# A graph kernel's third pass: gathered chunks used eight batches later, three products written as one operation

## The diff under test

Three things are done. The one-hot `w_eq` and the three weight parts are multiplied by one operation of 1500 elements per partition in place of three of 500, and the layouts of `w_dh` and `w_part` put the part inside the pair of columns for it. VectorE and TensorE use the gathered chunks two steps (`VLAG`), that is eight batches, later, so that 28 steps take the chunks, the third to the thirtieth; the number of chunks in a step, `VT`, stays 7. ScalarE takes the sums of the chunks out correspondingly later.

```diff
--- before.py
+++ after.py
@@ -104,8 +104,10 @@
     VB = VD // P
     VRING = 20
     DSTEPS = ND * GB // 4
-    VT = -(-VN // DSTEPS)
-    assert V0 + DSTEPS * VT <= RSLOTS and VN >= (DSTEPS - 2) * VT
+    VLAG = 2
+    VSTEPS = DSTEPS - VLAG
+    VT = -(-VN // VSTEPS)
+    assert V0 + VSTEPS * VT <= RSLOTS and VN >= (VSTEPS - 2) * VT
     VBASE = [(V0 + n) // BLC * P + RANGE[(V0 + n) % BLC] - VD for n in range(VN)]
     VLAST = [max(n for n in range(VN) if VBASE[n] // GD <= k) for k in range(NG - ND)]
     VFIRST = [min(n for n in range(VN) if (VBASE[n] + RD - 1) // GD >= k) for k in range(NG - ND)]
@@ -295,7 +297,7 @@
 
 
         w_lo = oh_half[:, 0:2 * BW * P].rearrange("p (a g j c) -> p a g j c", a=2, j=P, c=2)
-        w_dh = oh_half[:, 2 * BW * P:2 * BW * (P + 3 * WC)].rearrange("p (a k g j c) -> p a k g j c", a=2, k=3, j=WC, c=2)
+        w_dh = oh_half[:, 2 * BW * P:2 * BW * (P + 3 * WC)].rearrange("p (a g k j c) -> p a g k j c", a=2, k=3, j=WC, c=2)
         w_eq = sb("w_eq", [P, 2, WC * BW], BF16).rearrange("p a (g j c) -> p a g j c", j=WC, c=2)
 
         h3_words = H3.rearrange("p t f -> p (t f)").bitcast(F32)
@@ -307,7 +309,7 @@
         v_ix = h3_words[:, v_end - 2 * VRING:v_end].bitcast(I32)
 
         WN = ND * GB * BW
-        w_part = h3_words[:, v_end:v_end + 3 * WN // 2].bitcast(BF16).rearrange("p (k c) -> p k c", k=3)
+        w_part = h3_words[:, v_end:v_end + 3 * WN // 2].bitcast(BF16).rearrange("p (g k c) -> p g k c", k=3, c=2)
 
         bank = [ctx.enter_context(nc.psum_tensor(f"bank{i}", [P, 512], F32))[:, :] for i in range(8)]
 
@@ -850,16 +852,16 @@
             def onehots_weighted(b, k):
 
                 c0 = b * (4 * BW) + k * BW
+                g0 = b * (2 * BW) + k * (BW // 2)
                 dve.wait_ge(s_built, b * 4 + (NBATCH + 4 + k - 1))
                 dve.wait_ge(s_oh, b * 4 + (NBATCH + k - 1))
                 v.tensor_tensor(w_eq[:, k % 2], iotas(P, BW // 2, 1, WC), pairs(keyB[:, ds(c0, BW)], WC),
                                 ALU.is_equal).then_inc(s_weq, 1)
                 v.tensor_tensor(w_lo[:, k % 2], iotas(P, BW // 2, 0, P), pairs(loB[:, ds(c0, BW)], P), ALU.is_equal)
                 dve.wait_ge(s_weq, b * 4 + (k + 1))
-                for part in range(3):
-                    last = v.tensor_tensor(w_dh[:, k % 2, part], w_eq[:, k % 2],
-                                           pairs(w_part[:, part, ds(c0, BW)], WC), ALU.mult)
-                last.then_inc(s_oh, 1)
+                shape = [P, BW // 2, 3, WC, 2]
+                v.tensor_tensor(w_dh[:, k % 2], w_eq[:, k % 2].unsqueeze(2).to_broadcast(shape),
+                                w_part[:, ds(g0, BW // 2)].unsqueeze(3).to_broadcast(shape), ALU.mult).then_inc(s_oh, 1)
 
             def general_onehots(n, q):
 
@@ -924,13 +926,13 @@
                 dve.wait_ge(s_built, NBATCH + 4)
                 dve.wait_ge(s_wr, 1)
                 dve.wait_ge(s_pdv, 2 * NT)
-                rest = ew1C[:, 0:WN]
+                rest = ew1C[:, 0:WN].rearrange("p (g c) -> p g c", c=2)
                 for k in range(2):
-                    v.tensor_copy(w_part[:, k, :], rest).then_inc(s_wpart, 1)
+                    v.tensor_copy(w_part[:, :, k, :], rest).then_inc(s_wpart, 1)
                     dve.wait_ge(s_wpart, 2 * k + 1)
-                    v.tensor_tensor(rest, rest, w_part[:, k, :], ALU.subtract).then_inc(s_wpart, 1)
+                    v.tensor_tensor(rest, rest, w_part[:, :, k, :], ALU.subtract).then_inc(s_wpart, 1)
                     dve.wait_ge(s_wpart, 2 * k + 2)
-                v.tensor_copy(w_part[:, 2, :], rest).then_inc(v_ready, 1)
+                v.tensor_copy(w_part[:, :, 2, :], rest).then_inc(v_ready, 1)
                 dve.wait_ge(v_ready, 1)
 
                 def gathered_onehots(b, half):
@@ -942,16 +944,17 @@
                     v.tensor_tensor(v_oh[:, half], v_eq, ew1R[:, ds(b * VT + (V0 - VB * BLC), VT)].unsqueeze(
                         1).to_broadcast([P, RD, VT]), ALU.mult).then_inc(v_ohs, 1)
 
-                def step(b, half):
-                    gathered_onehots(b, half)
+                def dense_step(b):
                     for k in range(4):
                         onehots_weighted(b, k)
 
-                with dve.Fori(0, DSTEPS // 2) as i:
+                for b in range(VLAG):
+                    dense_step(b)
+                with dve.Fori(0, VSTEPS // 2) as i:
                     for half in range(2):
-                        step(i * 2 + half, half)
-                if DSTEPS % 2:
-                    step(DSTEPS - 1, 0)
+                        gathered_onehots(i * 2 + half, half)
+                        dense_step(i * 2 + (half + VLAG))
+                assert VSTEPS % 2 == 0
 
             for q in range(3):
                 with dve.If(fast == 1):
@@ -1273,7 +1276,7 @@
                                 normed(((0, 1), (2, 3), (4,))[j])
 
                             for k in range(NG - ND - 1):
-                                if q == 2 and g * (GB // 4) + j == VLAST[k] // VT + 1:
+                                if q == 2 and g * (GB // 4) + j == VLAST[k] // VT + 1 + VLAG:
                                     take_gathered(k)
                         if g > 0:
                             take_agg(q, g - 1)
@@ -1446,7 +1449,7 @@
                                        start=True, stop=True)
                     else:
                         for part in range(3):
-                            mm = t_.matmul(to, w_lo[:, i % 2, w // 2, :, w % 2], w_dh[:, i % 2, part, w // 2, :, w % 2],
+                            mm = t_.matmul(to, w_lo[:, i % 2, w // 2, :, w % 2], w_dh[:, i % 2, w // 2, part, :, w % 2],
                                            start=(part == 0), stop=(part == 2))
                 mm.then_inc(s_built, 1)
 
@@ -1582,8 +1585,8 @@
                                 for hi in range(NT * max(i - 1, 0) // (GB - 1), NT * i // (GB - 1)):
                                     apply(q, g - 1, hi)
                             if q == 2:
-                                batch = g * GB + i
-                                for n in range(VT * batch // 4, min(VT * (batch + 1) // 4, VN)):
+                                batch = g * GB + i - 4 * VLAG
+                                for n in range(max(VT * batch // 4, 0), min(VT * (batch + 1) // 4, VN)):
                                     gathered(n)
                 with pe.Else():
                     general_pass(q, q)
```

## The computation

```python
def _layernorm(x): ...                     # over the 128 features, no scale

def conv(feat, W, b):                      # graph convolution
    h = (feat * out_norm[:, None]) @ W
    return segment_sum(h[src], dst) * in_norm[:, None] + b

# 3125 nodes, 103125 edges sorted by dst, 128 features, float32
h = relu(_layernorm(x))
h = relu(conv(h, W1, b1))                  # first pass
h = conv(h, W2, b2)                        # second pass
x = x + segment_sum(h[src] * edge_weight1, dst)   # third pass: the change acts here
h = relu(_layernorm(x))
x = x + relational_layer(h, src, dst, edge_type_16, ...)   # fourth stage: 16 relations and a time decay
```

## Where the time went without the edit

| what | before |
|---|---|
| time, median of 3 runs | 1900.3 us (1898.74 to 1902.3) |
| profiled execution, own time | 1905.75 us |
| profiled execution, span | 1903.7 us |
| granted TensorE clock, mean | 0.843 |
| busy over the span: TensorE products, weight loads, VectorE, ScalarE, GpSimd | 1502.9, 1113.9, 1170.6, 360.7, 1123.2 us |
| third pass in the span | about 457 to 782 us |

### Its profile

The page is one execution under the profiler, slowest core; times in us unless marked ns, Lnnn a source line. Parts: engine busy times, 40 slices in busy tenths (PEclk is TensorE's granted clock), DMA queues, the critical chain, the costliest instruction groups (busy, mean ns, idle before and its releaser), DMA issues.

```text
span 1903.7 us, 42935 instructions
## 1 busy us (share of the span) xinstructions
PE 1502.9 (79%) x16187; PEld 1113.9 (59%) x16187; DVE 1170.6 (61%) x3773; ACT 360.7 (19%) x830; POOL 1123.2 (59%) x1087
## 2 busy tenths in 40 slices
PE   3746998995888899668777888778887888878886
PEld 3633665554866677436555666556665666656654
DVE  7989995205898888534554555555555455554554
ACT  7164555000222222310010000000001000000000
POOL 1500000782777774057777777777777777777772
PEclk9977999997599999767888888887788788887887
DMA  4302200311111111023222222332222222222221
GB/s 118 99 1 95 123 2 15 152 65 50 48 47 48 47 49 28 27 82 81 79 78 79 80 78 80 80 80 80 79 79 78 80 78 80 80 79 80 80 78 35
DMA packets 65418, 133.03 MB, mean 70 GB/s; under 512 B 19891, under 2 KB 45478, under 8 KB 64055
## 3 DMA queue, kind: packets, MB, share of 16 engines
q0 software_dynamic: 47280, 99.19, 19.4%
q1 hardware_dynamic: 18052, 32.56, 4.9%
HBM read 114.44 MB, written 17.24 MB: 69 GB/s over the span
## 4 chain that ended last, share of the span: by engine, by line
PE 32%; POOL 24%; DVE 17%; issue 15%; DMA 8%; ACT 2%; DVEq 1%; POOLq 0%; SPq 0%; ACTq 0%
POOL arena L570 17%; PE bank L1640 9%; POOL H L549 7%; PE bank L1472 6%; DMA arena<-table_scratch,arena 6%; DVE oh_words L846 4%; DVE arena L1055 3%; PE bank L1660 3%; PE bank L1643 2%; PE bank L1645 2%; PE bank L1449 2%; PE bank L1476 2%; DMA H<-table_scratch,H 1%; DVE arena L698 1%; PE bank L1489 1%
## 5 line engine op out<-in xcount | busy, mean ns | idle before, releaser
L570 POOL DMA_INDIRECT arena<-table_scratch,arena x831 | 798.6, 961 | 335.0 <-issue 232.0
L1640 PE MATMUL bank<-arena 128*128 128x256 bf16 (+15 forms) x3369 | 589.7, 282 | 58.7 <-DMA arena<-table_scratch,arena 58.4
L1643 PE MATMUL bank<-arena 128*128 128x48 bf16 x2493 | 506.5, 225 | 0.0
L1640 PEld LDWEIGHTS bank<-arena 128*128 128x128 bf16 x3369 | 313.3, 110 | 141.0 <-DMA arena<-table_scratch,arena 68.2
L1030 DVE TENSOR_TENSOR arena<-arena 128x80 bf16<-128x80 bf16 (+1 forms) x342 | 86.6, 294 | 385.2 <-PE bank L1645 381.9
L1643 PEld LDWEIGHTS bank<-arena 128*128 128x128 bf16 x2493 | 278.2, 112 | 1.3
L549 POOL DMA_INDIRECT H<-table_scratch,H x196 | 211.8, 1081 | 64.9 <-issue 54.0
L1472 PE MATMUL bank<-arena,H 128*128 128x400 bf16 x1200 | 229.4, 337 | 3.0 <-DVE H L383 3.0
L1330 ACT COPY arena<-bank 128x512 f32<-128x512 f32 x98 | 59.0, 602 | 879.3 <-PE bank L1645 879.3
L1034 DVE TENSOR_SCALAR arena<-iota_h,arena 128x256 bf16<-128x256 int16 x831 | 181.5, 295 | 0.0
L1645 PE MATMUL bank<-arena 128*16 128x16 bf16 x831 | 157.1, 189 | 0.0
(11 more groups left out here) (248 smaller groups left out, 1877.1 us busy)
## 6 DMA issues: line engine op xcount, KB each, us to landing
arena<-table_scratch,arena POOLq DMA_INDIRECT x831
spill_scratch<-arena SPq DMA_DIRECT2D x4, 2500.0 KB, 7.8
arena<-spill_scratch SPq DMA_DIRECT2D x4, 2500.0 KB, 9.6
H<-table_scratch,H POOLq DMA_INDIRECT x196
table_scratch<-H SPq DMA_DIRECT2D x5, 480.0 KB, 2.9
table_scratch<-H SPq DMA_DIRECT2D x1, 1600.0 KB, 7.1
out_dram<-arena SPq DMA_DIRECT2D x24, 64.0 KB
edge_scratch<-arena SPq DMA_DIRECT2D x1, 1160.2 KB
```

Source lines behind the costliest of these rows:

```text
L570: g.indirect_dma_start(ring[:, n, :], None, table3, bass.IndirectOffsetOnAxis(ap=idxs[:, n:n + 1], axis=0)).then_inc(landed[n // RJ], 16)
L1640: t_.matmul(bank[q % 2][:, (a0 - q * QD) * R:(a1 - q * QD) * R], row, seg[:, (a0 - d0) * R:(a1 - d0) * R], start=False, stop=False, skip_g ...
L1643: t_.matmul(bank[2][:, 0:3 * P].rearrange("p (k d) -> p k d", d=P)[:, :, d0:d0 + RD], row, tim, start=False, stop=False, skip_group_check= ...
```

## Expected

GpSimd's gathers bound the pass's end: last landing about 739 us, some 10 us of closing products and rearranged waits, end put at 754 us. Saving 28 us gives 1900 - 28 = 1872 us, range 1860 to 1892 us in 8 of 10 cases.

## Timing with the edit

The kernel now needs 0.61% more time.

| kernel | median | runs | ratio to before, 95% interval |
|---|---|---|---|
| before | 1901.3 us | 1898.74 to 1902.32, n = 4 | |
| changed | 1912.9 us | 1910.15 to 1913.9, n = 4 | 1.0061 (1.0043 to 1.0078) |

The change made the kernel 11.6 us slower, where 28 us less had been forecast. The profiled execution took 1910.15 us and shows a span of 1908.1 us; its third pass ends at 789.2 us, where it ended at 781.7 us before (the end of the last product of `apply_part`). The two profiled spans are only 4.4 us apart, since the profile of before is of a slower execution than the four of the table. From the end of the pass to the end of the span it is 1118.9 to 1122.0 us in the profiles of all eight kernels of this document, so the differences arise in the third pass, to within 3 us.

What follows compares the result with a forecast made beforehand.

Steps and rivals of the forecast that it cites:

- The gathers' pace: Third pass: 196 GpSimd gathers of 1.08 us, gaps about 0.3 us, cannot end much before 736 us.
- The one product: VectorE's dense batches: drops two starts, 0.15 us a batch, 18 us in all; none counted separately, keeps VectorE from becoming the bound.
- 0.51 ns an element and 0.08 us a start: VectorE operation cost taken from the 500- and 1280-element rows, used to price the single multiplication.
- The rival that was named, half the rate per element: VectorE's wider pattern: 0.55 us more in each of 120 batches, 66 us; end at 1921 us; slower overall given 0.11.
- most of 39 us of waits for landings: TensorE in the third pass: eight batches between issue and use remove most landing waits, 28 us of the 39.
- The end of the pass: Third pass: last gather landed about 739 us, some 10 us of closing products and rearranged waits, end at 754 us.

## Afterwards

### Why the prediction was wrong

The main cause of the measured 11.6 us is that GpSimd's gathers slowed down, from 1.081 to 1.214 us each, because of the one long product that VectorE now runs beside them. With the one product of 1500 elements alone the kernel took 22.6 us more than before; with the product cut into three operations in the same layout, and the lag kept, it was back at the time of before (1902.2 us). With one pause a batch put into the changed kernel it fell by 18.5 us, to 1894.4 us, although VectorE then needs more time. That VectorE's batches, packed tighter, leave GpSimd fewer openings fits these runs; what makes an opening is not settled.

- **The gathers' pace was taken as fixed, and that step failed.** The prediction let the 196 gathers end near 736 us, as before, since the change touches none of them. They ended near 765 us. A gather takes 0.94 us while VectorE stands still; in the changed kernel 57 of the 196 took 1.5 us or more, up to 1.68 us, where 3 did before. Two of them, of 1.61 us each, ended about 0.05 us after the long product had handed over to VectorE's next operation.
- **The one product was counted as harmless or better, and that step failed, too.** Its price was right: 0.93 us for 1500 elements, no halved rate, and 0.14 us less per dense batch, where 0.15 us had been worked out. (The 0.51 ns an element and 0.08 us a start behind that do not come out of the mean durations that the prediction names, which give 0.52 ns and 0.15 us; they come out of the times from one start to the next, 0.33 and 0.73 us.) But VectorE did not set the end, and the one product alone raised the mean gather from 1.081 to 1.197 us. The rival that was named, half the rate per element, did not come; its 0.55 us a batch was too small for what it said, as 0.51 ns more for each of 1500 elements, less the 0.15 us, are about 0.61 us.
- **The lag was to take most of 39 us of waits for landings away; in the changed kernel they were 41 us.** It put eight batches of VectorE's work without a pause at the very time when GpSimd starts. In the changed kernel 23 gathers were under way or done by 500 us, for 28 with the one product alone and 29 before. With the lag alone the first copy of 20 indices took 14.5 us, and the kernel was as fast as before (ratio 1.0009, 0.9996 to 1.0023). With the one product in place the lag did save 11 us (1923.6 against 1912.9 us).
- **The end of the pass was put too early, even without the slower gathers.** The prediction let the pass end at 754 us, 15 us after the last landing. With the lag alone and a pause the last gather was issued at 738.1 us, as early as before, and TensorE waited for no landing at all; yet the pass ended at 772.6 us, 9 us earlier than before and not 28, as TensorE waited 48.2 us for VectorE in place of the landings. From its last wait for a landing TensorE had 55 us of work before the change and 60 us after it, since the last 14 batches hold the products of the last group, and with the lag more of the chunks.

The Trainium skill, SBUF — State Buffer, section "Who interferes with whom", says that a VectorE instruction with two inputs in SBUF contends with a GpSimd instruction that reads SBUF. The trace agrees for the copy of the indices in part: it took 14.5 us beside unbroken products and comparisons with the lag alone, but 0.38 us beside three products in the kernel before. The same section reports that `tensor_tensor`, the operation of these products, was not seen to stall a DMA that GpSimd issues; here the one product did slow such DMAs, 1.61 us for 0.94, and the measurement decides.

It stays open why the first copy found no opening for seven batches beside three products (14.5 us, in five operations a batch) and found one at once beside one product (0.76 us, in three), beside three products in the kernel before (0.38 us), and with the lag alone and the pause (0.29 us, over before the next pause). So neither the number of operation ends nor the pauses are the whole rule; where in VectorE's batch the copy starts was not varied by itself. Of the edits, the pause helped the kernel's time both with one product and with three.

### What to carry to other kernels

Where GpSimd issues DMAs beside a busy VectorE, take the pace of the issues from the stretch in which VectorE is busiest, and expect it to change with VectorE's operations: fewer and longer ones can cost more than they save. When an engine that is not the bottleneck is packed tighter, ask which engine runs slower beside it; a wait put in on purpose is a cheap test, and here it was also the gain. And before a wait is counted as won, add up what the waiting engine still has to do behind the last one.

### What was not expected of the hardware

The first GpSimd copy of 20 words per partition took 14.5 to 15.0 us in three kernels, all with the lag and with five or six short operations of VectorE a batch, and 0.3 to 0.9 us in the other five, in which VectorE's two-input bf16 operations also followed each other closely; each kernel was looked at in one profiled execution. In all three it ended in VectorE's first pause, one of 0.15 us. VectorE's operations overlap a little (an operation of 0.82 us is followed by the next after 0.73 us), so that a semaphore wait on the operation just before is what made a pause here: 0.17 us a batch in the changed kernel.
